# A regrouped chain of short VectorE operations, and a residual sum moved from GpSimd to an adding transfer

## What was changed

- The inverse square root takes seven operations in place of nine, on 128x36 values (the unscaled variances are carried along). The integer guess takes one operation and one quartic polynomial takes the place of the two correction steps.
- `x_two` and `x_mean` become one `x_sum`, `x_var` and `t_var` one `variances`. The product and the maximum of the cosine become one operation. `next_rows` goes, because the row offsets of all tiles are made once at the start.
- The sum of residual and feed-forward result is no longer a GpSimd operation into o_pm. GpSimd issues a transfer that adds zb (fp16) into t_pm (float32) in SBUF, and the store reads t_pm.
- The order of the work in a slot is changed on VectorE, TensorE, ScalarE and GpSimd (VectorE's order stands below; on TensorE the first matching matmuls now follow `ffn1(s, 0)`, `hidden2(s)` and `ffn1(s, 1)`, and conv comes after the third of them).

```diff
-        va = sb("va", [P, 3 * J])
-        ra = [sb(f"ra{b}", [P, 3 * J]) for b in range(RING)]
-        r_t = sb("r_t", [P, 3 * J])
+        va = [sb(f"va{b}", [P, 4 * J]) for b in range(2)]
+        ra = [sb(f"ra{b}", [P, 4 * J]) for b in range(RING)]
+        eps = sb("eps", [P, 2 * J])
...
         zb = sb("zb", [P, JC], F16)
-        o_pm = [sb(f"o_pm{b}", [P, JC]) for b in range(2)]
...
@@ -295,12 +296,12 @@
                     sp.dma_start(xp[t % RING][:], x_pm[t]).then_inc(s_xp[t % RING], 16)
                 if run.live(s, STORE):
                     t = s - STORE
-                    run.wait(s_o, t + 1)
-                    sp.dma_start(out[t], o_pm[t % 2][:]).then_inc(s_os[t % 2], 16)
+                    run.landed(s_o, t)
+                    sp.dma_start(out[t], t_pm[t % RING][:]).then_inc(s_os[t % RING], 16)
...
             def output(s):
+
                 if run.live(s, STORE):
                     t = s - STORE
                     run.wait(s_zb, t + 1)
                     run.wait(s_t, 2 * (t + 1))
-                    run.landed(s_os, t - 2)
-                    pool.tensor_tensor(o_pm[t % 2][:], t_pm[t % RING][:], zb[:], ALU.add).then_inc(s_o, 1)
+                    run.wait(s_dev, t + 1)
+                    run.apart()
+                    pool.dma_start(t_pm[t % RING][:], zb[:], accum_op=ALU.add).then_inc(s_o[t % 2], 16)
 
             def low_x(s):
                 if run.live(s, SPLIT):
@@ -423,9 +427,9 @@
             def slot(s):
                 lock(s)
                 t_norm(s)
+                product(s)
+                t_center(s)
                 gather_x(s)
...
                             run.wait(s_dev, t + 1)
-                            run.wait(s_va, t)
+                            run.wait(s_rt, s - MATCH)
                             run.apart()
                         ins = act.activation(sq_junk[:, j * C:(j + 1) * C], t_dev[t % 2][:, j * C:(j + 1) * C],
-                                             ACT.Square, accum_out=sq_t[:, j:j + 1])
+                                             ACT.Square, accum_out=va[(s + 1) % 2][:, J + j:J + j + 1])
...
@@ -874,14 +882,8 @@
                     t = s - SELECT
                     run.wait(s_rt, t + 1)
                     run.wait(s_yd, NG * (t + 1))
-                    steps.done("cos", dve.tensor_tensor(cosj[:], best_y[t % 2][:], ra[t % RING][:, 0:J], ALU.mult))
-
-            def best_cos(s):
-                if run.live(s, SELECT):
-                    t = s - SELECT
-                    steps.need("cos")
-                    run.apart()
-                    steps.done("top", dve.max(top[t % 4][:], cosj[:]))
+                    steps.done("top", dve.tensor_tensor_reduce(cosj[:], best_y[t % 2][:], ra[t % RING][:, 0:J], 1.0, -3e38,
+                                                               ALU.mult, ALU.max, top[t % 4][:, 0:1]))
...
-            def x_two(s):
-                if run.live(s, MATCH):
-                    st = stats[(s - MATCH) % 2]
-                    steps.done("two", dve.tensor_tensor(m_two[:], st[:, :, 2], st[:, :, 5], ALU.add))
-
-            def x_mean(s):
+            def x_sum(s):
                 if run.live(s, MATCH):
                     t = s - MATCH
                     st = stats[t % 2]
-                    steps.done("mean", dve.tensor_tensor(mean2_x[t % RING][:], st[:, :, 1], st[:, :, 4], ALU.add))
+                    steps.need("x")
+                    steps.done("sum", dve.tensor_tensor(x_sums[t % RING][:], st[:, :, 1:3], st[:, :, 4:6], ALU.add))
...
             def x_norm(s):
                 if run.live(s, MATCH):
-                    steps.need("sq")
-                    steps.done("norm", dve.tensor_tensor(va[:, 0:J], m_two[:], m_sq[:], ALU.add))
-
-            def x_var(s):
-                if run.live(s, MATCH):
-                    steps.need("norm")
-                    steps.done("va", dve.tensor_scalar(va[:, J:2 * J], va[:, 0:J], 1.0 / C, 1e-6, ALU.mult, ALU.add))
-
-            def t_var(s):
-                if run.live(s, NORM):
-                    run.wait(s_sq, s - NORM + 1)
-                    dve.tensor_scalar(va[:, 2 * J:], sq_t[:], 1.0 / C, 1e-5, ALU.mult, ALU.add).then_inc(s_va, 1)
+                    t = s - MATCH
+                    steps.need("sq", "sum")
+                    steps.done("norm", dve.tensor_tensor(va[s % 2][:, 0:J], x_sums[t % RING][:, :, 1], m_sq[:], ALU.add))
+
+            def variances(s):
+
+                if run.live(s, MATCH) or run.live(s, NORM):
+                    if run.live(s, MATCH):
+                        steps.need("norm")
+                    if run.live(s, NORM):
+                        run.wait(s_sq, s - NORM + 1)
+                        run.apart()
+                    steps.done("va", dve.scalar_tensor_tensor(va[s % 2][:, 2 * J:], va[s % 2][:, 0:2 * J], 1.0 / C, eps[:],
+                                                              ALU.mult, ALU.add))
...
@@ -992,35 +989,34 @@
                 if run.live(s, STORE):
                     t = s - STORE
                     run.wait(s_z, 2 * (t + 1))
-                    run.wait(s_o, t)
+                    run.landed(s_o, t - 1)
                     dve.tensor_tensor(zb[:], z16[:], f2_b[:].rearrange("p j c -> p (j c)"), ALU.add).then_inc(s_zb, 1)
 
             def root(s, k):
 
                 if run.live(s, MATCH) or run.live(s, NORM):
-                    r = ra[(s - MATCH) % RING]
+                    v, r = va[s % 2], ra[(s - MATCH) % RING]
                     if k == 0:
-                        if run.live(s, MATCH):
-                            steps.need("va")
-                        if run.live(s, NORM):
-                            run.wait(s_va, s - NORM + 1)
-                        steps.done("r", dve.tensor_scalar(r_t[:].bitcast(I32), va[:].bitcast(I32), 1, None,
-                                                          ALU.logical_shift_right))
-                        return
-                    steps.need("r")
-                    if k == 8:
-                        dve.scalar_tensor_tensor(r[:], r_u[:], 5.0, r1[:], ALU.add, ALU.mult).then_inc(s_rt, 1)
-                        return
-                    steps.done("r", [
-                        lambda: dve.tensor_scalar(r[:].bitcast(I32), r_t[:].bitcast(I32), -1.0, float(0x5F3759DF),
-                                                  ALU.mult, ALU.add),
-                        lambda: dve.tensor_tensor(r_t[:], r[:], r[:], ALU.mult),
-                        lambda: dve.scalar_tensor_tensor(r_u[:], r_t[:], -0.5 * 0.375, va[:], ALU.mult, ALU.mult),
-                        lambda: dve.scalar_tensor_tensor(r1[:], r_u[:], 1.5 * 0.375, r[:], ALU.add, ALU.mult),
-                        lambda: dve.tensor_tensor(r_t[:], r1[:], r1[:], ALU.mult),
-                        lambda: dve.scalar_tensor_tensor(r_v[:], r_t[:], 1 / 0.375 ** 2, va[:], ALU.mult, ALU.mult),
-                        lambda: dve.scalar_tensor_tensor(r_u[:], r_v[:], -10.0 / 3, r_v[:], ALU.add, ALU.mult),
-                    ][k - 1]())
+                        steps.need("va")
+                        steps.done("guess", dve.tensor_scalar(r_t[:].bitcast(I32), v[:].bitcast(I32), -0.5, float(0x5F1A56BF),
+                                                              ALU.mult, ALU.add))
+                    if k == 1:
+                        steps.need("guess")
+                        steps.done("square", dve.tensor_tensor(r_u[:], r_t[:], r_t[:], ALU.mult))
+                    if k == 2:
+                        steps.need("square")
+                        steps.done("w", dve.tensor_tensor(r_v[:], r_u[:], v[:], ALU.mult))
+                    if k == 3:
+                        steps.need("w")
+                        steps.done("first", dve.scalar_tensor_tensor(r_u[:], r_v[:], QUARTIC[0], r_v[:], ALU.add, ALU.mult))
+                    if k == 4:
+                        steps.done("second", dve.scalar_tensor_tensor(r1[:], r_v[:], QUARTIC[2], r_v[:], ALU.add, ALU.mult))
+                    if k == 5:
+                        steps.need("first")
+                        steps.done("part", dve.scalar_tensor_tensor(r_t[:], r_u[:], QUARTIC[1], r_t[:], ALU.add, ALU.mult))
+                    if k == 6:
+                        steps.need("part")
+                        dve.scalar_tensor_tensor(r[:], r1[:], QUARTIC[3], r_t[:], ALU.add, ALU.mult).then_inc(s_rt, 1)
 
             def y_max(s, g):
                 if run.live(s, MATCH):
@@ -1053,13 +1049,15 @@
                     t = s - CONV
                     j0, j1 = HALF[n]
                     run.wait(s_cv, 2 * t + n + 1)
+                    if n == 0:
+                        run.landed(s_os, t - RING)
                     dve.tensor_tensor(t_pm[t % RING][:, j0 * C:j1 * C], bank[2 + n][:, 0:(j1 - j0) * C],
...
             def slot(s):
+                mix_sims(s)
+                x_dif(s)
                 cos(s)
                 low_part(s)
-                best_cos(s)
```

(161 more changed lines are left out.)

## The program it belongs to

```python
x = x + conv_ref(ln_over_channels(x))      # 3x3 patches matched with 512 prototypes
t = x as tokens of 96 channels
t = t + ffn_ref(ln_over_channels(t))       # 96 -> 384 -> 96, fp8 operands, fp16 sums
```

## Where the time went without the edit

| | before |
|---|---|
| median time of three | 2237.98 us (2236.76 to 2238.84) |
| time of the profiled execution | 2232.82 us |
| its span in the profile | 2231.0 us |
| VectorE (DVE) busy | 2111.6 us (95%) |
| TensorE matmul (PE) busy | 2007.8 us (90%) |
| ScalarE (ACT) busy | 1834.2 us (82%) |
| GpSimd (POOL) busy | 1548.6 us (69%) |
| granted TensorE clock, mean | 0.975 of full speed |
| chain that ended last | DVE 42%, PE 23%, POOL 22%, issue 11% |

### Its profile

How to read it: one execution, slowest core, us unless ns; L and a number is a source line. 1 busy time by engine, 2 the same in 40 slices (tenths; PEclk the granted TensorE clock), 3 DMA queues, 4 the chain that set the end, 5 groups by cost and what they waited for, 6 DMA issues and landing times.

```text
span 2231.0 us, 47761 instructions
## 1 busy us (share of the span) xinstructions
PE 2007.8 (90%) x13105; PEld 1485.3 (67%) x13105; DVE 2111.6 (95%) x7422; ACT 1834.2 (82%) x5381; POOL 1548.6 (69%) x1041
## 2 busy tenths in 40 slices
PE   5889999999999999999999999999999999999865
PEld 4566766667666676666766667676666766767653
DVE  7889999999999999999999999999999999999952
ACT  1158888888888888888888888888888888888886
POOL 2467677777767767677676777767777677777742
PEclk9899999999999999999999999999999999999975
DMA  3212323222232232322323232232322323223101
GB/s 98 76 58 81 99 82 107 81 91 96 87 101 82 90 97 85 103 81 91 97 84 104 82 97 92 89 98 82 105 83 89 99 81 99 89 89 98 42 37 48
DMA packets 65481, 193.34 MB, mean 87 GB/s; under 512 B 13688, under 2 KB 15938, under 8 KB 65218
## 3 DMA queue, kind: packets, MB, share of 16 engines
q1 hardware_dynamic: 52866, 170.80, 23.8%
q0 software_dynamic: 10240, 18.89, 2.9%
q10 hardware_dynamic: 2112, 0.60, 0.1%
HBM read 133.23 MB, written 57.02 MB: 85 GB/s over the span
## 4 chain that ended last, share of the span: by engine, by line
DVE 42%; PE 23%; POOL 22%; issue 11%; ACT 2%; POOLq 1%; DMA 0%; ACTq 0%; DVEq 0%
DVE best_y L1031 14%; POOL xl L400 6%; DVE stats L1040 5%; PE bank L701 5%; POOL prod L379 5%; POOL o_pm L391 4%; POOL t_dev L368 4%; DVE h L1048 4%; PE y_ps L646 3%; POOL tq L356 3%; PE y_ps L648 3%; PE y_ps L647 3%; DVE top_v L1070 2%; DVE w_index L1077 2%; DVE t_pm L1056 2%
## 5 line engine op out<-in xcount | busy, mean ns | idle before, releaser
L1031 DVE TENSOR_REDUCE best_y<-y_ps 128x2 f32<-128x1024 f32 (+1 forms) x640 | 698.0, 1107 | 17.5 <-PE y_ps L648 14.6
L463 ACT CAST y<-bank 128x384 f16<-128x384 f32 x1152 | 554.1, 481 | 72.8 <-PE bank L671 68.4
L646 PE MATMUL y_ps<-proto_hi,xh 96*128 96x512 f32 x1152 | 573.4, 498 | 43.6 <-DVE best_y L1031 16.1
L356 POOL TENSOR_TENSOR tq<-t_dev,ra 128x864 fp8e5<-128x864 f32 x128 | 209.4, 1636 | 537.8 <-DVE ra L1012 537.8
L671 PE MATMUL bank<-tqt,f_w 96*128 96x384 f16 x1152 | 392.6, 341 | 141.6 <-ACT y L463 110.4
L472 ACT ACTIVATE h<-h 128x1152 fp8e5<-128x1152 f16 x384 | 448.8, 1169 | 68.3 <-DVE h L1048 68.2
L647 PE MATMUL y_ps<-proto_lo,xh 96*128 96x512 f32 x1152 | 460.4, 400 | 0.0
L648 PE MATMUL y_ps<-proto_hi,xl 96*128 96x512 f32 x1152 | 459.6, 399 | 0.0
L671 PEld LDWEIGHTS bank<-tqt,f_w 96*128 96x128 f16 x1152 | 111.6, 97 | 382.2 <-ACT y L463 266.6
L400 POOL TENSOR_TENSOR xl<-xc,xh 96x1152 fp32r<-96x1152 f32 x128 | 336.9, 2632 | 26.5 <-ACT xh L533 15.8
L1048 DVE TENSOR_SCALAR h<-y,f_b 128x1152 f16<-128x1152 f16 x384 | 306.9, 801 | 22.5 <-ACT y L463 22.5
(11 more groups left out here) (133 smaller groups left out, 4115.9 us busy)
## 6 DMA issues: line engine op xcount, KB each, us to landing
xc<-x_cm SPq DMA_DIRECT2D x128, 432.0 KB, 3.9
xp<-x_pm SPq DMA_DIRECT2D x128, 432.0 KB, 4.6
out<-o_pm SPq DMA_DIRECT2D x128, 432.0 KB, 2.4
xsel<-x_pm,x_index POOLq DMA_INDIRECT x128, 2.5
wsel<-proto_rows,w_index POOLq DMA_INDIRECT x128, 4.7
proto_rows<-proto SPq DMA_DIRECT2D x1, 384.0 KB, 2.7
proto<-w_mask SPq DMA_DIRECT2D x1, 192.0 KB, 3.7
f_f<-w_1t ACTq DMA_DIRECT2D x1, 144.0 KB
```

Source lines behind the costliest of these rows:

```text
L463: act.copy(y16[:, q, r, 0:TOK], bank[0][:, 0:TOK]).then_inc(s_y16, 1)
L646: pe.matmul(y, hi, proto_hi[:], start=True, stop=False)
L1031: dve.tensor_reduce(best_y[t % 2][:, j0:j1], y_ps[n % 2][:, 0:j1 - j0, :], AX_X, ALU.max).then_inc(s_yd, 1)
```

## A guess before measuring

The prediction took VectorE, busy 95% of the span, as the bound: 0.65 us a slot over some 130 full slots makes 85 us, so 2238 - 85 = 2153, or about 2150 us, 8 times in 10 between 2100 and 2210.

## On the chip

Run time went down by 3.6%.

The changed kernel took 2155.35 us (median; 2153.09 to 2164.85) beside 2238.41 us for the kernel before on the same chip: a ratio of 0.9637, 95% interval 0.9606 to 0.9668. It is 83 us faster.

The account below looks back on a forecast made before the run.

Parts of the forecast that it names:

- VectorE bounds the kernel before: Where the change acts, VectorE is busy 95% of the span; GpSimd idles about 4 us a slot awaiting its root.
- The term of VectorE: About six short VectorE operations fewer a slot save 0.65 us of 16.43 us, all on the path; 85 us overall.
- Some 130 full slots at that gain: The 0.65 us saved a slot, taken over some 130 full slots, makes 85 us.
- The cap: TensorE's 14.8 us of work fits a 15.8 us slot with less slack; some gain may become TensorE or ScalarE waits.
- a way of filling the gaps between root steps: On VectorE, regrouping puts other work between dependent root steps, saving perhaps 0.1 us a slot; 36 columns give back about as much.
- The transfer: GpSimd 0.8 us shorter, worth little: On GpSimd a 0.98 us issue replaces the 1.82 us sum; little gain by itself, since GpSimd waits 4 us a slot.
- The strongest way to a slower kernel: On GpSimd's queue, transfer and later index delay the prototype gather; 1 us a slot lost beyond the gain, about 2280 us; slower 0.11.

Follow-up runs that it names:

- short group alone: Kernel before with only VectorE's shortened operations (seven root steps, merged sums, variances and cosine), each in its old place, sum on GpSimd: 2206.86 us, ratio 0.9865.

## Looking back

### Why the time was forecast rightly, and where the reasons were wrong

**The main cause.** Two limits lay one behind the other, and only the shorter group and the new orders together removed both. The table gives each kernel's slot (first to last start of GpSimd's token scaling between 300 and 1900 us, by their number; before: (1899.3 - 309.8) / 97) and VectorE's busy time in it (its busy share of those 1600 us times the slot; before: 1583.44 / 1600 x 16.39).

| kernel | median us | slot us | VectorE busy, us a slot | idle |
|---|---|---|---|---|
| before | 2235 to 2238 | 16.39 | 16.22 | 0.17 |
| short group alone | 2206.9 | 16.17 | 15.45 | 0.72 |
| new orders alone | 2249.9 | 16.67 | 16.46 | 0.20 |
| short group and new orders, sum on GpSimd | 2127.9 | 15.72 | 15.69 | 0.02 |
| the whole change | 2155.4 | 15.96 | 15.68 | 0.28 |

The short group takes 0.77 us a slot off VectorE, in the old orders (16.22 - 15.45) as in the new (16.46 - 15.69). In the old orders 0.55 us of it became idle time, and VectorE then waited 0.65 us a slot for TensorE's matching results, since the chain through TensorE and ScalarE there takes 16.17 us. The new orders remove that wait, and cost VectorE 0.24 us a slot. Alone they make the kernel 12 us slower, the short group alone 28 us faster, both together 107 us faster. The adding transfer then took back some 27 us.

The engines' time in that stretch, of the kernel before and with the short group alone (from the second number on, busy us of TensorE's matmuls, its weight loads, VectorE, ScalarE and GpSimd):

```profile
300.00:1900.00 1600.00, 1488.73 (x9969) 1103.02 (x9968) 1583.44 (x5576) 1393.59 (x4103) 1175.92 (x781) 1.00 0.29 92
```

```profile
300.00:1900.00 1600.00, 1486.67 (x10098) 1112.81 (x10096) 1528.61 (x5145) 1405.12 (x4159) 1189.90 (x792) 1.00 0.29 93
```

**VectorE bounds the kernel before.** Right. Both kernels whose VectorE work was left as it was stayed at the old time or near it: 2249.9 us with the new orders alone, 2228.1 us with the transfer alone. But it bounded it by little: with the transfer alone the chain that ended last was already TensorE's and ScalarE's (60% and 21%), at a slot of 16.29 us.

**The term of VectorE: 0.65 us of a slot, all of it on the path, 85 us.** The work was a little undersized: 0.77 us. "All of it on the path, because VectorE has hardly any other idle time" is the step that failed. Little idle time says that VectorE limits now. It does not say how far behind the next limit lies, and that was 0.22 us (16.39 - 16.17). With the short group alone the gain was 28 us.

**Some 130 full slots at that gain.** This was wrong as well. In 116 slots all 13 stages hold a tile. From the start of GpSimd's token scaling in the first of them to that in the slot behind the last, they took 2078.8 - 179.2 = 1899.6 us before and 2013.8 - 161.8 = 1852.0 us after: 48 us, or 0.41 us a slot in place of 0.65. The other 28 of the 76 us between the two profiled executions (2231.0 and 2155.1 us) were saved at the start and the end, where some stages are empty and for which the forecast had no term. The new orders save there: 17 us by themselves, although they lengthen the full slots by 33 us, and 29 us with the short group; the short group alone saves 2 us there.

**The cap: TensorE's work of 14.8 us leaves room for a slot of 15.8 us.** It named the right engines and said that some of the gain might turn into waits there. Its size was wrong, because it was taken from a busy share. What counts is the loop with its waits: with the short group alone TensorE waits for ScalarE to empty the bank of the first feed-forward matmul, ScalarE works in its own fixed order, and the loop took 16.17 us though TensorE was busy 93% of that stretch (1486.67 of 1600 us). That wait (us between 300 and 1900 us, times, longest), 0.72 us a slot:

```profile
PE bank L675 <- ACT y L467: 71.7, 192, 0.6
```

In the kernel after it is 1.0 us in the same stretch.

**The new orders had no term in the sum.** That was the largest omission: with the short group in place they are worth 2206.9 - 2127.9 = 79 us, some 27 of them at the start and the end. They were read as a way of filling the gaps between root steps (about 0.1 us). The run with the orders alone excludes that they bring this by themselves.

**The transfer: GpSimd 0.8 us shorter, worth little.** Half right. GpSimd was spared 0.7 us and the transfer alone brought 7 us. But its bytes were left out of the sum. In the new orders it costs 27 us against the sum on GpSimd, and with a ninth of the bytes the kernel took 2117.8 us. So it is luck that the forecast came out within 6 us. Its omissions offset each other: the new orders, which let the group count and shortened the start and the end, against the VectorE time that they add and a transfer that cost.

**The strongest way to a slower kernel: the gather of prototypes lands late and the product waits.** The wait came about: 54.2 us of it between 300 and 1900 us, 0.54 us a slot. In most slots GpSimd's 2.25 us of slack before the next root took it up.

But the costliest path was another one, through ScalarE. In its new order ScalarE weights the gathered prototypes (wterm) earlier, and it waits for the same gather: 103.2 us in that stretch, and not at all in the kernel before. Five slots make most of what the transfer costs. The median length of a full slot is 15.70 us with the transfer and 15.68 us with the sum on GpSimd, but five slots of the kernel after last 17.9 to 20.2 us, 17 us in all beyond the median, more than half of the 29 us that its full slots are longer. In each of the five the gather landed 6.0 to 7.3 us after its issue (the median is 5.5), ScalarE waited 2.1 to 2.8 us for it, and TensorE 1.2 to 2.1 us for ScalarE. Then TensorE's granted clock fell from 1.00 to 0.50, the 1.2 GHz level (in the slot shown below its matching matmuls start 0.43 us apart in place of 0.23), and VectorE waited for matching results, 1.5 to 3.0 us. One of them, from the chain, the timelines and the engine time of four us (the granted clock is the third number from the end):

```profile
1225.46 6.88 DMA wsel<-proto_rows,w_index
```

```profile
1232.36 0.37 ACT L557 ACTIVATE wterm<-wsel,rest 128x96 f32<-128x96 f32 x1 [2.55 <-DMA wsel<-proto_rows,w_index]
```

```profile
1233.34 0.42 PE L664 MATMUL bank<-ident,tq 128*96 128x128 f16 x4 [1.72 <-ACT h1h L548]
```

```profile
1236.00:1240.00 4.00, 4.00 (x27) 3.21 (x25) 2.19 (x3) 2.60 (x7) 2.89 (x4) 0.50 0.16 39
```

```profile
1241.20 1.22 DVE L1027 TENSOR_REDUCE best_y<-y_ps 128x2 f32<-128x1024 f32 x1 [3.01 <-PE y_ps L652]
```

With the sum on GpSimd the longest full slot is 16.47 us, and the granted clock stays at 1.00 between 300 and 1900 us. VectorE's full bill was 26.7 us of waits in that stretch, 0.27 us a slot: 9.9 us for xp, 9.0 us for matching results, all of it in four of the five long slots (the fifth lies before the stretch), and 7.8 us for the product. That is far from the 1 us a slot beyond the gain that was priced.

**What stays open.** Which of the four engines' new orders removes the wait for matching was not separated. TensorE's is the likeliest: it takes matching ahead of other work and moves a dense layer back, out of the stretch in which VectorE waited. That is read from the order and was not run alone. Neither was ScalarE's earlier weighting put back by itself, so its part in the cost of the transfer is read from the waits; and why the gather lands late in just those five slots was not followed up. That the transfer alone brings 7 us in the old orders, though GpSimd has slack there, has no explanation here.

### What to carry to other kernels

An engine that is busy nearly all the time (here 1583 of 1600 us) hides the next limit: before pricing a saving at full rate, time the loop of waits that comes second, and if it is close, plan the saving and the reordering as one change, since either alone may show little. Price the start and the end of a pipeline apart from its full slots. A transfer that replaces an engine's operation has to be priced by its bytes on the DMA engines as well, against the loads whose landing a tight order now waits for; and look at the longest slots, not the mean alone. When a change has three parts, run them apart: here the best kernel that computes the whole result is the change without its transfer, at 2127.9 us.

### What the runs showed of the hardware

**The adding transfer.** It moves 432 KB within SBUF in 3.8 us from issue to landing and takes GpSimd 0.98 us to issue. Against the same kernel with the sum on GpSimd, the DMA engines' mean busy share between 300 and 1900 us was 0.42 in place of 0.30. Loads of xp landed in 5.2 us in place of 4.6, the gathers in 5.5 in place of 4.7 (medians). The Trainium skill (DMA: Bandwidth & Descriptors, SWDGE vs HWDGE vs iDMA) says that only transfers issued from GpSimd can accumulate; no run here tried another engine.

**GpSimd after the issue.** The two operations that follow the issue last longer: the split 3.02 us in place of 2.63, the small subtraction after it 0.88 in place of 0.47 (medians, kernel after and the same kernel with the sum on GpSimd). With a ninth of the bytes they are as long (3.01 and 0.88 us), so it is not the bytes; part of the first is that its record begins before that of the issue ends (0.33 us in one slot). The cause was not tested.

**A short VectorE operation beside a GpSimd one.** GpSimd's and VectorE's timelines of the kernel after around the end of one GpSimd operation:

```profile
1001.50 0.87 POOL L413 TENSOR_TENSOR h1l<-h1f,h1h 113x128 fp32r<-113x128 f32 x1
```

```profile
1001.96 0.45 DVE L930 TENSOR_TENSOR m_dif<-stats 128x9 f32<-128x9 f32 x1
1002.34 0.16 DVE L885 CUSTOM_DVE_ANT_0 cosj<-best_y,ra 128x9 f32<-128x9 f32 x1
```

The difference of 128x9 values takes 0.45 us, where it takes 0.16 us in the kernel before, and ends at 1002.41 us, just after GpSimd's operation (1002.37). It is stretched like this in 52 of the 101 slots between 300 and 1900 us. In the kernels with the sum on GpSimd and the new orders it is the cosine that is stretched so, to 0.43 us. This is most of the 0.24 us a slot that the new orders add to VectorE: with the new orders alone the cosine grew from 189 to 428 ns. The Trainium skill (SBUF — State Buffer, SBUF: two separate sides) says that the two engines share a pair of ports as an exclusive lock, which a VectorE operation with two SBUF inputs and a GpSimd operation that reads SBUF cannot hold at once: the one that starts first keeps it for its whole length, and the other blocks. The trace agrees: GpSimd's operation started first, and the VectorE operation took 0.45 us and ended 0.04 us after it.
